# Decoder kernel, first layer: the cross term as two fused VectorE instructions, four one-off jobs on other engines or at other places in their queues, and the first expert pass one tick earlier

## The chip, the cores and the metric

The kernel runs on one Trainium2 chip, on all 8 of its cores. The batch of 128 is split over the cores, 16 sequences of 64 tokens each, and no core needs another. The metric is device microseconds of the slowest core.

## The reference

Two decoder layers. Each adds three blocks to the residual rows `x`. Only the first layer is touched by the change. Cut to what matters:

```python
x = x + L0_attn(layernorm(x))                    # 16 heads of 8, additive mask from phases
x = x + L0_xattn(layernorm(x), ctx, ctx)         # cross term
x = x + L0_ffn(layernorm(x))                     # 8 experts, top 2, and a shared one
x = x + L1_attn(layernorm(x))
x = x + L1_xattn(layernorm(x), ctx, mask)
x = x + L1_ffn(layernorm(x))

def L0_xattn(q, k, v):                           # r_t = 0.9 r_(t-1) + k_t v_t
    kv = swapaxes(k * v, 0, 1)
    _, rs = scan(lambda r, kv_t: (0.9 * r + kv_t,) * 2, zeros, kv)
    return q * swapaxes(rs, 0, 1)

def layernorm(x):
    return (x - mean(x)) / sqrt(var(x) + 1e-5)
```

So the cross term adds `(x - mean) * rstd * r` to each row. The expert block computes `swiglu((xt w1 + b1) * (xt w3 + b3)) w2 + b2` for all 9 experts (the shared one first) and weighs the 8 routed ones with the scores of the two that the gate picks.

## The kernel before

A core has 1,024 tokens, held as NT = 8 row tiles of 128 tokens (`kept_x`). Four tiles (JT = 4) make a half of 512 tokens. The first layer is `first_layer`. Every engine gets its own instruction list, written out by `at_ticks`: each stage is a triple (first tick, number of items, function), and in each tick the stages are called in the order in which they stand in that engine's call. So an engine runs its list strictly in order, and semaphores between the engines decide when each item starts. An item that waits holds everything behind it on its engine.

**Attention.** For row tile i: TensorE makes the scores in tick i (`scores`, L519 and L525), VectorE takes the row maximum (`shift`, L759) and subtracts it (L762), ScalarE takes the exponential (L969), TensorE turns the weights in tick i + 1 (L544), ScalarE copies them out of PSUM (L974), TensorE weighs the values in tick i + 2 (L555). In tick i + 3 VectorE divides by the sums (`normalise`, L767 and L769), TensorE turns the result (L576; from tile 4 on behind the weights of its tick), ScalarE copies it (L987), TensorE projects it (L582), and VectorE adds it to the rows (`residual`, L784), and takes mean and variance for the cross term (L138 and L143 on `one_cln_...`). There is one PSUM pair for the scores, so the scores of tile i + 1 wait until `shift` of tile i is through.

**Cross term.** GpSimd turns the variance into 1/sqrt and a shift (`cross_invert`: L152, L153, L155). One tick later ScalarE applies them (`normalise_cross`, L184 with `one_cln_...` operands). Another tick later, in tick i + 5, VectorE's `cross` multiplies with the context scan `one_rT` (L792), adds to the rows (L794) and measures them again (`one_eln_...`). The context scan itself is made once per half: ScalarE squares (`square_context`, L978), VectorE scans (`run_context`, L779, in ticks 0 and 1), TensorE turns it (L569), ScalarE copies it (L982).

**Front of the experts.** GpSimd inverts the `one_eln` moments (`expert_invert`), ScalarE normalises (`normalise_front`, tick i + 5, `late(5, ...)`), TensorE turns (`turn_front`, L591, `late(6, ...)`), ScalarE copies twice (`front`, L992 and L993), GpSimd takes the low part (`part_rows`, L418). `late` puts tiles 0 to 4 in successive ticks and the rest two ticks further on.

**Expert passes.** A pass is one expert on one half: four groups of three 512-column matmuls (`hidden_products`, L43 to L45), ScalarE adds a bias (`body`, L1016), VectorE multiplies and clamps (`products`, L846, L850, L852), ScalarE takes silu (L1024), VectorE multiplies (L862); three ticks later TensorE multiplies with the down weights (`outputs`, L647). Pass m runs in tick BODY + m, with BODY = 10. The first pass needs the low parts of the first four tiles and the eight copied weight tiles. The gate's products (`gate_logits`, L601) stand in tick LOGITS[0] = 10 ahead of the first pass, and wait for `out_ready` of all eight tiles; VectorE's routing steps hang on them (`route_scores`, `route_pick`, `route_mix`). The weights of an expert are split in a high part by ScalarE (`part_up`, L997) and a low part by GpSimd (L424). In ticks 8 and 9 TensorE runs products whose result nobody reads (`busy_after_scores`, L531, four in a call, two calls in a tick).

**One-off work.** ScalarE copies the values of both halves into `early_vblock` in tick 0 (`values`, L940, four instructions); the keys are spread over eight head masks for each half (`spread_keys`; `BY_DVE`, `BY_ACT` and `BY_POOL` say which engine takes which heads: of the second half VectorE one, ScalarE four (L946), GpSimd three (L398)); GpSimd combines the second layer's latent weights in ticks 2 to 5 (`combine`, the last of them L451 with 128x1024).

The second layer follows behind a barrier of all engines.

## Time and profile before

| what | value |
|---|---|
| runs of the kernel, us | 384.3, 419.5, 382.38 (median 384.3) |
| the profiled execution, us | 382.57 |
| its span from first to last instruction, slowest core, us | 380.8 (core 2; cores 376.6 to 380.8) |
| granted TensorE clock, mean of core 2 | 0.982 |
| first score products | 17.8 us |
| first expert product | 75.3 us |

The first layer takes a bit over 160 us of the span. All times in rows are microseconds from the span's start on core 2 unless marked ns. The granted clock is a share of full speed; 1.00 is 2.4 GHz and 0.5 is 1.2 GHz.

### The profile page before, as it was taken

To read this page: it belongs to the slowest core of one execution; us is meant where nothing else is said; L and a number is where in the kernel's file an instruction comes from. 1 tells how busy PE (TensorE), PEld (TensorE's weight loads), DVE (VectorE), ACT (ScalarE), POOL (GpSimd) and SP (SyncE) were. 2 spreads that over 40 slices of the span, in tenths; PEclk is the share of its full clock that TensorE was granted. 3 is DMA by queue.
4 is the path that set the end of the run, shared out by engine and by line. 5 is a ranking of instruction groups with operands and counts; after the bars stand their busy time and mean duration, and the time that the engine had idled before them with its cause. 6 is when DMAs were issued, how large, how long until landed. Compare 5 with 4: busy or idle time off the path is not lost. (4 is left out here: it accounts for less than half of the span.)

```text
span 380.8 us, 9443 instructions; the slowest of 8 cores (376.6 to 380.8 us)
## 1 busy us (share of the span) xinstructions
PE 339.4 (89%) x3633; PEld 267.5 (70%) x3633; DVE 263.0 (69%) x588; ACT 220.0 (58%) x416; POOL 162.0 (43%) x238
## 2 busy tenths in 40 slices
PE   2878978988999999978899988889999999999994
PEld 0445656766887887554778776867676788988884
DVE  4666687569979887468995459678663468665554
ACT  4976746467797787846568655246756544222220
POOL 5423478643824445558566317629930220000000
PEclk9998988999999999999999999899999999999999
DMA  7700002130000000074000002000301010000000
GB/s 187 233 2 1 3 3 71 75 93 3 0 3 0 3 1 0 3 185 153 3 3 3 0 14 103 2 2 3 114 0 57 0 57 2 2 0 29 0 2 28
DMA packets 4669, 13.69 MB, mean 36 GB/s; under 512 B 1289, under 2 KB 1426, under 8 KB 4370
## 3 DMA queue, kind: packets, MB, share of 16 engines
q1 hardware_dynamic: 4626, 13.10, 11.5%
q8 instruction: 29, 0.48, 0.5%
q14 instruction: 14, 0.11, 0.1%
HBM read 12.57 MB, written 0.52 MB: 34 GB/s over the span
## 5 line engine op out<-in xcount | busy, mean ns | idle before, releaser
L1978 ACT ACTIVATE kept_qT<-two_bank 128x512 f32<-128x512 f32 x32 | 19.0, 598 | 45.5 <-PE two_bank L45 45.4
L1811 DVE TENSOR_TENSOR kept_qT<-two_bank,kept_qT 128x512 f32<-128x512 f32 x32 | 21.8, 690 | 21.8 <-PE two_bank L45 19.8
L436 POOL TENSOR_TENSOR kept_x<-one_key_memory,kept_x 128x512 f32<-128x512 f32 x19 | 25.5, 1340 | 26.1 <-ACT one_key_memory L1016 22.0
L43 PE MATMUL one_bank<-kept_xnT_high,one_up_high 128*128 128x512 f32 x72 | 29.6, 411 | 3.8 <-DVE one_key_memory L846 3.6
L846 DVE SCALAR_TENSOR_TENSOR one_key_memory<-one_bank,one_up_b,one_key_memory 128x512 f32<-128x512 f32 x36 | 26.1, 746 | 9.6 <-ACT one_key_memory L1016 9.4
L1638 PEld LDWEIGHTS two_bank<-two_key_memory,kept_qT 128*128 128x128 f32 x256 | 30.6, 192 | 1.4 <-issue 0.3
L1638 PE MATMUL two_bank<-two_key_memory,kept_qT 128*128 128x128 f32 x256 | 31.1, 275 | 0.2 <-DVE kept_x L1824 0.2
L1016 ACT ACTIVATE one_key_memory<-one_bank,one_up_b 128x512 f32<-128x512 f32 x36 | 24.4, 694 | 9.8 <-PE one_bank L45 8.7
L45 PE MATMUL one_bank<-kept_xnT_high,one_up_low 128*128 128x512 f32 x72 | 28.2, 392 | 0.0
L44 PE MATMUL one_bank<-kept_xnT_low,one_up_high 128*128 128x512 f32 x72 | 28.1, 391 | 0.0
L43 PE MATMUL two_bank<-kept_xnT_high,two_up_high 128*128 128x512 f32 x64 | 26.4, 413 | 0.1
L45 PE MATMUL two_bank<-kept_xnT_high,two_up_low 128*128 128x512 f32 x64 | 25.2, 394 | 0.0
L44 PE MATMUL two_bank<-kept_xnT_low,two_up_high 128*128 128x512 f32 x64 | 25.0, 391 | 0.0
L1038 ACT ACTIVATE one_key_memory<-one_bank,one_cw 128x128 f32<-128x128 f32 x64 | 18.2, 375 | 5.8 <-PE one_bank L647 5.6
L647 PEld LDWEIGHTS one_bank<-one_down_memory,one_key_memory 128*128 128x128 f32 x144 | 18.0, 191 | 2.5 <-issue 0.8
L1347 POOL TENSOR_TENSOR two_e<-two_e,two_inv 128x1024 f32<-128x1024 f32 x8 | 15.2, 1905 | 10.4 <-DVE two_inv L1751 10.4
L1340 POOL TENSOR_TENSOR two_scored<-two_scored,two_top 128x1024 f32<-128x1024 f32 x8 | 15.2, 1903 | 9.7 <-DVE two_top L1744 9.6
L1824 DVE SCALAR_TENSOR_TENSOR kept_x<-two_bank,two_cw,kept_x 128x128 f32<-128x128 f32 x64 | 17.9, 343 | 1.9 <-PE two_bank L1638 1.6
L1315 POOL TENSOR_TENSOR two_scored<-two_scored,two_top 128x1024 f32<-128x1024 f32 x8 | 15.2, 1904 | 8.8 <-DVE two_top L1681 8.6
L647 PE MATMUL one_bank<-one_down_memory,one_key_memory 128*128 128x128 f32 x144 | 19.0, 277 | 0.0
L43 PEld LDWEIGHTS one_bank<-kept_xnT_high,one_up_high 128*128 128x128 f32 x72 | 13.6, 188 | 7.4 <-issue 5.1
L1588 PEld LDWEIGHTS two_bank<-two_wout,two_oT_memory 128*64 128x64 f32 x256 | 13.9, 137 | 3.6 <-issue 3.3
(329 smaller groups left out, 921.6 us busy)
## 6 DMA issues: line engine op xcount, KB each, us to landing
one_up<-in_up SPq DMA_DIRECT2D x3, 768.0 KB, 7.8
two_ao_memory<-in_up SPq DMA_DIRECT2D x4, 512.0 KB, 4.3
two_wout<-in_xout SPq DMA_DIRECT2D x1, 1024.0 KB, 11.8
two_key_memory<-in_down SPq DMA_DIRECT2D x1, 1024.0 KB, 6.4
...
```

The source lines that it names most:

```text
L43: pe.matmul(out, w_high, m_high, start=True, stop=False)
L44: pe.matmul(out, w_high, m_low, start=False, stop=False)
L45: return pe.matmul(out, w_low, m_high, start=False, stop=True)
L436: pool.tensor_tensor(rows, weighed[:, n % RING], rows, ALU.add).then_inc(added, 1)
L647: last = pe.matmul(bank[:, EXPERT_BANK + n % 2, at], hidden[:, m % R, at], down[:, y, :], start=True, stop=True)
L846: dve.scalar_tensor_tensor(out=prod[:, m % R, hf, :], in0=bank[:, H_BANK + 2 * hf + 1, :], scalar=up_b[:, ei, 2 * hf + 1:2 * hf + 2], in1= ...
L1016: act.activation(first[:, m % R, hf, :], bank[:, H_BANK + 2 * hf, :], ACT.Identity, bias=up_b[:, ei, 2 * hf:2 * hf + 1]).then_inc(first_re ...
L1038: last = act.activation(weighed[:, n % RING, j, :], product[:, j, :], ACT.Copy, scale=cw[:, s * JT + j, y:y + 1])
L1638: last = pe.matmul(bank[:, EXPERT_BANK + m % 2, at], hidden[:, m % RING, c, at], down[:, m % E, c, :], start=(c == 0), stop=(c == 1))
L1811: dve.tensor_tensor(hidden[:, m % RING, hf, :], bank[:, H_BANK + 2 * hf + 1, :], first[:, m % RING, hf, :], ALU.mult)\
L1824: last = dve.scalar_tensor_tensor(out=row(t), in0=bank[:, EXPERT_BANK + m % 2, j * P:(j + 1) * P], scalar=cw[:, t, ei:ei + 1], in1=row(t), ...
L1978: act.activation(first[:, m % RING, hf, :], bank[:, H_BANK + 2 * hf, :], ACT.Silu).then_inc(first_ready, 1)
```

## The change

Six edits, all in the first layer.

1. **Cross term.** `residual` ends with a new `cross_centre`: one SCALAR_TENSOR_TENSOR on VectorE, `crossed = (x - mean) * rT`, which needs the mean but not rstd. `cross` begins with a new `cross_add`: `x = crossed * rstd + x`. ScalarE's `normalise_cross` goes, and so do VectorE's multiplication and addition and GpSimd's shift instruction (`invert_only`).
2. **Cross term one tick up.** `cross`, `expert_invert`, `normalise_front`, `turn_front`, `front` and `part_rows` all stand one tick earlier.
3. **Values.** VectorE copies those of the second half (two instructions), ScalarE those of the first.
4. **Keys of the second half.** ScalarE spreads one head in place of four, GpSimd six in place of three.
5. **Context.** ScalarE squares behind the exponential of its tick, no longer ahead of it; VectorE scans in ticks 1 and 2.
6. **Expert passes.** BODY is 9; everything counted from it moves with it. The first gate products stay in tick 10 (`LOGITS = (BODY + 1, BODY + 5)`), now behind the first pass. `busy_after_scores` runs in tick 8 only.

```diff
+    def centre(dve, out, row, by, i, done):
+        dve.wait_ge(moments_done, i + 1)
+        dve.scalar_tensor_tensor(out=out, in0=row, scalar=moments[:, i, 0:1], in1=by, op0=ALU.subtract, op1=ALU.mult).then_inc(done, 1)
+    def add_scaled(dve, row, centred, i, done):
+        dve.wait_ge(shift_done, i + 1)
+        dve.scalar_tensor_tensor(out=row, in0=centred, scalar=rstd[:, i:i + 1], in1=row, op0=ALU.mult, op1=ALU.add).then_inc(done, 1)
...
-        BODY, LATER, ADD_LATER = 10, 3, 4
-        LOGITS = (BODY, BODY + 5)
+        BODY, LATER, ADD_LATER = 9, 3, 4
+        LOGITS = (BODY + 1, BODY + 5)
...
-        BY_DVE, BY_ACT, BY_POOL = (range(0, 4), range(0, 1)), (range(4, 5), range(1, 5)), (range(5, HP), range(5, HP))
+        BY_DVE, BY_ACT, BY_POOL = (range(0, 4), range(0, 1)), (range(4, 5), range(1, 2)), (range(5, HP), range(2, HP))
...
             def residual(i):
...
                 cross_measure(dve, row, i)
+                dve.wait_ge(rT_ready, i // JT + 1)
+                cross_centre(dve, crossed[:, i % 2, :], row(i), rT[:, i, :], i, multiplied)
 
             def cross(i):
-                mid = lambda t: crossed[:, t % 2, :]
-                dve.wait_ge(crossed_ready, i + 1)
-                dve.wait_ge(rT_ready, i // JT + 1)
-                dve.tensor_tensor(mid(i), rT[:, i, :], mid(i), ALU.mult).then_inc(multiplied, 1)
                 dve.wait_ge(multiplied, i + 1)
-                dve.tensor_tensor(row(i), row(i), mid(i), ALU.add).then_inc(x2_ready, 1)
+                cross_add(dve, row(i), crossed[:, i % 2, :], i, x2_ready)
...
-            at_ticks(dve, (3, NT, normalise), *each(LOGITS[:1], route_scores), (BODY, 2 * EX, products), (5, NT, cross), (0, NT, shift),
+            at_ticks(dve, (3, NT, normalise), *each(LOGITS[:1], route_scores), (BODY, 2 * EX, products), (4, NT, cross), (0, NT, shift),
                      (3, NT, residual),
-                     (2, 1, lambda _: spread_keys(1)), (1, 1, bias_row), (0, 2, run_context),
+                     (2, 1, lambda _: spread_keys(1)), (1, 1, bias_row), (1, 2, run_context), (0, 1, lambda _: values(1)),
```

In the places below, `one_cln_...` are the moments and rstd of the cross term's norm, `one_eln_...` those of the experts' norm, `one_r_memory` holds the centred or normalised rows in the middle of the cross term, and `early_angle_memory` the attention's outputs.

VectorE, from the addition of the first row tile's attention output on. Before:

```order
L784 TENSOR_TENSOR kept_x<-one_bank,kept_x 128x128
L138 BN_STATS one_cln_stats<-kept_x 128x6
L143 BN_AGGR one_cln_moments<-one_cln_stats 128x2
L767 RECIPROCAL one_inv<-one_bank 128x16
L769 TENSOR_TENSOR early_angle_memory<-one_bank,one_inv 128x128
L759 TENSOR_REDUCE one_top<-one_bank 128x16
L762 TENSOR_TENSOR early_scored<-one_bank,one_top 128x1024
```

And now:

```order
L811 TENSOR_TENSOR kept_x<-one_bank,kept_x 128x128
L138 BN_STATS one_cln_stats<-kept_x 128x6
L143 BN_AGGR one_cln_moments<-one_cln_stats 128x2
L173 SCALAR_TENSOR_TENSOR one_r_memory<-kept_x,one_cln_moments,one_rT 128x128
L794 RECIPROCAL one_inv<-one_bank 128x16
L796 TENSOR_TENSOR early_angle_memory<-one_bank,one_inv 128x128
L178 SCALAR_TENSOR_TENSOR kept_x<-one_r_memory,one_cln_rstd,kept_x 128x128
L138 BN_STATS one_eln_stats<-kept_x 128x6
L143 BN_AGGR one_eln_moments<-one_eln_stats 128x2
L786 TENSOR_REDUCE one_top<-one_bank 128x16
L789 TENSOR_TENSOR early_scored<-one_bank,one_top 128x1024
```

The fused addition (L178) now stands three instructions behind the moments that its rstd is made from; before, a whole round of the list lay between them.

GpSimd, at the cross term's rstd of the third row tile. Before:

```order
L152 TENSOR_SCALAR one_cln_spread<-one_cln_moments 128x1
L153 TENSOR_TENSOR one_cln_rstd<-one_cln_spread,one_cln_power 128x1
L155 TENSOR_SCALAR one_cln_shift<-one_cln_moments,one_cln_rstd 128x1
L411 TENSOR_TENSOR kept_x<-kept_x,one_brow 128x512
L424 TENSOR_TENSOR one_up_low<-one_up,one_up_high 128x512
L451 TENSOR_TENSOR kept_latent_w<-kept_latent_w 128x1024
```

And now:

```order
L167 TENSOR_SCALAR one_cln_spread<-one_cln_moments 128x1
L168 TENSOR_TENSOR one_cln_rstd<-one_cln_spread,one_cln_power 128x1
L437 TENSOR_TENSOR kept_xnT_low<-kept_xnT,kept_xnT_high 128x128
L430 TENSOR_TENSOR kept_x<-kept_x,one_brow 128x512
L443 TENSOR_TENSOR one_up_low<-one_up,one_up_high 128x512
L470 TENSOR_TENSOR kept_latent_w<-kept_latent_w 128x1024
```

The shift is gone, the first low part of the front moved in, and a wide instruction follows each rstd as before.

TensorE, from the front transpose of the fourth row tile to the first expert product. Before:

```order
L591 MATMUL one_bank<-one_project_w,one_r_memory 128x128
L531 MATMUL one_bank<-kept_same 128x512 x4
L601 MATMUL one_bank<-one_gate,kept_xnT 128x8 x4
L43 MATMUL one_bank<-kept_xnT_high,one_up_high 128x512
```

And now, from the same place, and then from the end of the first pass to the second one's first product:

```order
L610 MATMUL one_bank<-one_project_w,one_r_memory 128x128
L550 MATMUL one_bank<-kept_same 128x512 x4
L43 MATMUL one_bank<-kept_xnT_high,one_up_high 128x512
...
L595 MATMUL one_bank<-one_project_w,early_angle_memory 128x128
L601 MATMUL one_bank<-one_project_w,early_angle_memory 128x128
L574 MATMUL one_bank<-early_vblock,early_pt_memory 64x18 x16
L610 MATMUL one_bank<-one_project_w,one_r_memory 128x128
L620 MATMUL one_bank<-one_gate,kept_xnT 128x8 x4
L43 MATMUL one_bank<-kept_xnT_high,one_up_high 128x512
```

The last weighing of values (L574) and the gate's products (L620) now stand between the first and the second pass.

## Rows read from the trace of the kernel before

**Rows 1.** The page: busy time of each engine, its share of the span, instructions.
```profile
PE 339.4 (89%) x3633; PEld 267.5 (70%) x3633; DVE 263.0 (69%) x588; ACT 220.0 (58%) x416; POOL 162.0 (43%) x238
```
**Rows 2.** By stretch: bounds, length, PE, PEld, DVE, ACT, POOL busy, clock, DMA.
```profile
22.50:39.04 16.54, 13.22 (x113) 8.00 (x109) 10.65 (x13) 12.49 (x19) 4.35 (x4) 0.90 0.01 1
39.04:63.32 24.28, 19.86 (x250) 14.45 (x250) 18.38 (x41) 14.35 (x25) 16.75 (x31) 0.93 0.01 2
63.32:75.32 12.00, 11.15 (x105) 8.93 (x105) 6.76 (x24) 6.69 (x17) 8.58 (x19) 0.86 0.35 116
75.32:94.43 19.11, 16.02 (x76) 12.59 (x76) 15.04 (x49) 12.61 (x27) 7.25 (x20) 1.00 0.16 48
```
**Rows 3.** Timeline, ticks 0 to 2: start, length, engine, line, tiles, [idle before].
```profile
22.03 2.60 ACT L940 ACTIVATE early_vblock<-one_bank 64x512 f32<-64x512 f32 x4 [0.46 <-PE one_bank L502]
...
23.81 0.73 PE L525 MATMUL one_bank<-one_mask_parts,kept_same 128*128 128x512 f32 x2
...
25.32 1.23 DVE L779 TENSOR_TENSOR_SCAN one_r_memory<-one_decay,one_r_memory 128x512 f32<-128x512 f32 x1 [2.81 <-ACT one_r_memory L978]
...
26.46 1.20 DVE L759 TENSOR_REDUCE one_top<-one_bank 128x16 f32<-128x1024 f32 x1
...
31.83 1.23 DVE L759 TENSOR_REDUCE one_top<-one_bank 128x16 f32<-128x1024 f32 x1 [1.58 <-PE one_bank L525]
```
**Rows 4.** Timeline of VectorE, one round of its list (ticks 7 and 8).
```profile
58.08 0.23 DVE L767 RECIPROCAL one_inv<-one_bank 128x16 f32<-128x16 f32 x1
...
59.67 0.29 DVE L792 TENSOR_TENSOR one_r_memory<-one_rT,one_r_memory 128x128 f32<-128x128 f32 x1 [1.03 <-ACT one_r_memory L184]
...
60.87 1.19 DVE L759 TENSOR_REDUCE one_top<-one_bank 128x16 f32<-128x1024 f32 x1
...
63.24 0.28 DVE L784 TENSOR_TENSOR kept_x<-one_bank,kept_x 128x128 f32<-128x128 f32 x1
...
64.09 0.23 DVE L767 RECIPROCAL one_inv<-one_bank 128x16 f32<-128x16 f32 x1
```
**Rows 5.** Timeline of VectorE and GpSimd: rstd, what follows, an addition beside it.
```profile
47.20 1.27 POOL L424 TENSOR_TENSOR one_up_low<-one_up,one_up_high 128x512 fp32r<-128x512 f32 x1
47.23 1.40 DVE L794 TENSOR_TENSOR kept_x<-kept_x,one_r_memory 128x128 f32<-128x128 f32 x1
...
52.31 0.18 DVE L143 BATCH_NORM_AGGREGATE one_cln_moments<-one_cln_stats 128x2 f32<-128x6 f32 x1
...
53.06 0.56 POOL L153 TENSOR_TENSOR one_cln_rstd<-one_cln_spread,one_cln_power 128x1 f32<-128x1 f32 x1 [0.18 <-POOL one_cln_spread L152]
...
56.60 2.36 POOL L451 TENSOR_TENSOR kept_latent_w<-kept_latent_w 128x1024 f32<-128x1024 f32 x1
```
**Rows 6.** Timeline of TensorE: unread products, gate, first expert product.
```profile
63.38 2.00 PE L531 MATMUL one_bank<-kept_same 128*128 128x512 f32 x4 [0.49 <-DVE early_scored L762]
...
73.20 1.17 PE L531 MATMUL one_bank<-kept_same 128*128 128x512 f32 x4
...
74.43 1.03 PE L601 MATMUL one_bank<-one_gate,kept_xnT 128*128 128x8 f32 x8
...
75.32 0.48 PE L43 MATMUL one_bank<-kept_xnT_high,one_up_high 128*128 128x512 f32 x1
```
**Rows 7.** Timeline of VectorE in the first expert passes.
```profile
77.22 0.75 DVE L846 SCALAR_TENSOR_TENSOR one_key_memory<-one_bank,one_up_b,one_key_memory 128x512 f32<-128x512 f32 x1 [1.24 <-ACT one_key_memory L1016]
79.13 0.75 DVE L846 SCALAR_TENSOR_TENSOR one_key_memory<-one_bank,one_up_b,one_key_memory 128x512 f32<-128x512 f32 x1 [1.16 <-ACT one_key_memory L1016]
...
92.90 1.62 DVE L846 SCALAR_TENSOR_TENSOR one_key_memory<-one_bank,one_up_b,one_key_memory 128x512 f32<-128x512 f32 x2
...
96.40 0.95 DVE L862 SCALAR_TENSOR_TENSOR one_key_memory<-one_key_memory 128x512 f32<-128x512 f32 x1
```
**Rows 8.** Columns as in rows 2: a stretch of TensorE's lower clock.
```profile
63.38:66.80 3.42, 3.42 (x12) 2.93 (x13) 2.07 (x8) 2.65 (x6) 2.97 (x8) 0.52 0.74 218
```
**Rows 9.** The eight additions as a group: busy, mean ns of one, idle before.
```profile
L794 DVE TENSOR_TENSOR kept_x<-kept_x,one_r_memory 128x128 f32<-128x128 f32 x8 | 4.5, 568 | 0.3
```

44 lines of the change are left out of this document (28 added, 16 removed).

## Prediction

> **What bounds the kernel now.** I read the page first. TensorE is busy for 89% of the span [rows 1], but that is a mean over stages. I then cut the first layer where the list of instructions turns: ticks 0 to 3, ticks 4 to 7, the two ticks without scores, and the first four expert passes [rows 2]. In the first three TensorE's granted clock is 0.86 to 0.93 although the shares look high: it is slower there, not fuller. Between 75.32 and 94.43 TensorE is busy 16.0 of 19.1 us and VectorE 15.0, and VectorE sets the pace. From 94.43 on products stand back to back on TensorE and the order is no longer touched. So what the change is worth is how much earlier the product at 94.43 starts. Behind it everything is the same and shifts along.
>
> In ticks 4 to 7 the loop is VectorE's. One round of its list, 58.08 to 64.09, is 6.01 us [rows 4]: division 0.56, a wait of 1.03 for ScalarE's normalised rows, multiplication, addition and moments 1.20, maximum and subtraction 2.37, residual and moments 0.85. Of these 4.98 are work.
>
> **Ticks 0 to 3.** Four values copies hold ScalarE from 22.03 for 2.60 us, then comes the square, and VectorE's scan waits 2.81 for it [rows 3]. The scores of tile 1 were complete at 24.54 (23.81 + 0.73), the reduction began at 26.46. In the change VectorE's free time takes two copies (by the 0.65 of ScalarE's, 1.3 us, done about 24.2), the scan stands a tick later, and the reduction begins at about 24.55: 1.9 gained. In tick 2 the reduction began at 31.83 after waiting 1.58 for scores made in a stretch of low clock; with less idle time in front of it I take 1.0 there. The scan moved out of tick 0 comes back in tick 2 (1.23), partly beside TensorE: 0.3 lost. ScalarE's three key spreads cost VectorE nothing before, and GpSimd's three more end far ahead of the scores of tile 4, their only reader. Together 2.6 gained; the bounds are 1.5 (clock unchanged) and 3.5.
>
> **Ticks 4 to 7.** The same count of VectorE instructions remains: two SCALAR_TENSOR_TENSOR for a multiplication and an addition, at the same 0.29 each (the nearest rows; the trace shows no such form at 128x128 from SBUF alone). Four rounds of 4.98 are 19.9. The wait for ScalarE goes. What is late next is rstd: from the moments at 52.31 to its end at 53.62 it takes 1.3 us [rows 5], and VectorE now has only centring (0.3) and the division (0.56) in between, so it arrives after 1.0 and waits 0.3 in each round. Then comes the port. At 47.23 an addition that began 0.03 behind GpSimd's L424 took 1.40 in place of 0.29 and ended with it [rows 5]. Now VectorE wakes just as GpSimd, behind rstd, goes on to its next wide instruction without a wait. I take GpSimd as first. The instructions behind the four rstd are one of 256 columns (0.7), L424 (1.3), and twice the low part of 128 columns (0.5). That makes the first three rounds longer by 0.9, 1.4 and 0.6.
>
> A rule of the Trainium skill bears on this (SBUF — State Buffer, Who interferes with whom): a VectorE instruction with two SBUF inputs contends with a GpSimd instruction that reads SBUF, and the later one waits to the end. By that rule fusing doesn't free the addition, since both new forms read two SBUF tensors; were they exempt, this stretch would come to 24.0. The row of the same form at 96.40, 0.95 us [rows 7], points the same way, but shows less than a full block.
>
> The fourth round is the worst. Behind the rstd of tile 2 GpSimd has the low part (0.5), an addition of 512 columns and one of the L424 form (1.3 each), and L451 with 2.36 [rows 5]: 5.4 us. Then it owes the experts' norm (1.3) and the next rstd (0.8), together 7.5, and VectorE's round is 5.7. With the low part behind it that is 2.6 more. Sum: 19.9 + 0.9 + 1.4 + 0.6 + 2.6 = 25.4 against 24.28: 1.1 lost. The bounds are 23.9 (GpSimd never first) and 27.
>
> **To the first expert product.** Before, 12.00 us lie between the last subtraction and L43 at 75.32 [rows 2]. The gate's products ahead of L43 (75.32 − 74.43 = 0.9 [rows 6]) go behind it, and of the two ticks that make up the other 11.1 one goes, with eight unread products. That leaves 5.6: 6.4 gained. At this point the change would be 2.6 − 1.1 + 6.4 = 7.9 ahead, at 67.4. The first pass also needs eight weight tiles copied and the first weights split; both run off the path and keep their ticks, ahead of it. No DMA is moved. SP's list is the same, and the two loads that wait for work of this layer wait for GpSimd's split and for the key spreads, which don't come later.
>
> **What is given back.** VectorE's list from L43 to the products of the fourth pass is 92.90 − 75.32 = 17.58 [rows 7]. Into it move one division (0.56), one residual with centring (0.85 + 0.3): 1.7. The gate's products wait for the last division, which stands behind the products of pass 0 on VectorE. TensorE, with passes 1 and on queued behind that wait, stands for 2 us. VectorE then waits 0.9 for the gate's products and 1.9 more (77.22 − 75.32) for pass 1, less 0.4 of routing: 2.4. The second product of pass 1 comes by TensorE's pace with 1.16 idle as at 79.13, which pass 1 did not have before, and silu's first use costs about 0.5. Sum 5.8, VectorE 17.6 to 23.4. At the product now at 94.43 TensorE had 0.6 of its own work in the way, which it no longer has: 5.3 given back.
>
> **Sum.** 2.6 − 1.1 + 6.4 − 5.3 = 2.6 us earlier. The profiled execution took 382.57 with a span of 380.8 (1.8 around it), so 380.0. The median of the runs shown, 384.3, is 1.7 above the profiled execution, and the lowest run, 382.38, at it; for that spread I put the time a little up, at 380.2.
>
> **Rivals.**
> 1. *The tick is kept.* If the port and the long GpSimd instruction cost little and VectorE's idle time in the first passes (2.4 + 1.16) turns out hidden, the 7.9 us remain almost whole: 382.6 − 7.9 = 374.7. For it speaks that VectorE is idle 5.2 of 12.0 us before 75.32 [rows 2]; against it that the gate's products now wait for a division which stands behind a whole pass.
> 2. *GpSimd becomes the bound of the attention.* If the centrings are held as well, by a wide instruction of 1.3 in two of the rounds, the 2.6 us are gone: 382.6. For it: 1.40 against 0.29 [rows 5]. Against it: the eight additions before have a mean of 568 ns [rows 9], so they lost 2.2 us together, two whole holds.
> 3. *Slower: TensorE's clock falls before the first pass.* The unread products of a tick are gone, and TensorE stands for 2 us between passes 0 and 1. Four 512-column products took 2.00 at a granted clock of 0.52, which is the 1.2 GHz level, and 1.17 at full clock [rows 6, 8]: 0.21 each. Passes 0 and 1 have 15 such products each: 3.1 us for a pass, 6.3 for both. With both passes slow: 380.0 + 6.3 = 386.3, slower than before. It decides from 2.6 us on, twelve products at the lower clock. Against it: TensorE is nearly full in the ticks just ahead.
> 4. *The change doesn't start the passes earlier*, because GpSimd's low part of the fourth tile is late. It would give 382. It stands first in GpSimd's tick, and nothing holds it beyond the round already counted.
>
> **How the numbers follow.** Forecast 0.62, rival 1 0.13, rival 2 with 4 0.15, rival 3 0.10. By the bounds of the terms the likeliest case alone runs from 377.5 to 382.5. To hold 8 in 10 I go to 375.5 toward rival 1 and to 385.0 toward rivals 2 and 3. 2% is 7.7 us here, about what a measurement of this kernel can tell from no change. From 384.3 faster by more needs under 376.6: most of rival 1 and little else, 0.12. Slower by more needs 392: 0.02.
>
> **What would show it.** Right: the first expert product near 67.4 (65.5 to 69); the addition L178 over 1 us long in some rounds, starting just behind a GpSimd instruction; a VectorE wait of 1 to 2 us for the cross term's rstd behind L470; TensorE idle about 2 us ahead of the gate's products; the fifth pass at 91 to 93. Wrong: a first product above 71, additions all at 0.3, no idle time ahead of the gate's products, or a granted clock below 0.9 in the first two passes.

## The result, and the profile after

| kernel | time, us | runs |
|---|---|---|
| before | 382.88 (380.92 to 419.5) | 6 |
| changed | 388.26 (387.4 to 389.03) | 6 |

The ratio is 1.0146, 95% interval 1.012 to 1.0173. The forecast was 380.2 with a range of 375.5 to 385.0: the sign was wrong and the time lies outside the range. In the profiled execution the changed kernel's slowest core is core 0 with a span of 385.6 us (the eight cores 381.8 to 385.6, before 376.6 to 380.8).

The stretches of [rows 2], cut at the same instructions, on core 0 of the changed kernel (bounds, length, busy PE, PEld, DVE, ACT, POOL, granted clock, DMA):

```profile
22.91:36.47 13.56, 12.68 (x145) 8.07 (x140) 12.04 (x16) 9.93 (x14) 6.36 (x7) 1.00 0.01 3
36.47:61.75 25.28, 19.23 (x219) 13.20 (x217) 20.60 (x45) 13.59 (x24) 18.17 (x34) 0.91 0.01 2
61.75:70.70 8.95, 8.53 (x52) 6.95 (x53) 4.09 (x15) 4.44 (x10) 3.24 (x7) 0.50 0.47 155
70.70:98.56 27.86, 22.08 (x118) 17.37 (x117) 15.96 (x53) 12.90 (x27) 9.91 (x22) 0.88 0.10 33
```

Ticks 0 to 3 take 13.56 against 16.54 (3.0 gained, forecast 2.6), ticks 4 to 7 take 25.28 against 24.28 (1.0 lost, forecast 1.1). In these two numbers the forecast holds. The next stretch is 8.95 where 5.6 was forecast, with the clock at 0.50 all through it; and from the first expert product to the fifth pass it is 27.86 where 24.4 was forecast (19.1 + 5.3), at 0.88.

But core 2 of before, from which the forecast was read, had a lowered clock in the first three stretches. On core 7 of before, which kept full clock in the first, third and fourth, the same cuts give:

```profile
23.00:38.04 15.04, 11.28 (x109) 6.83 (x104) 10.64 (x12) 12.06 (x19) 4.36 (x4) 1.00 0.01 2
38.04:62.75 24.71, 20.28 (x252) 13.92 (x252) 18.41 (x41) 14.86 (x25) 16.77 (x31) 0.93 0.01 2
62.75:73.17 10.42, 9.42 (x105) 7.63 (x105) 5.80 (x23) 6.58 (x17) 8.26 (x19) 1.00 0.39 134
73.17:92.23 19.06, 15.99 (x76) 12.59 (x76) 15.05 (x49) 12.61 (x27) 7.50 (x20) 1.00 0.15 48
```

Against this core the change gains 1.5 in ticks 0 to 3 and not 3.0, and loses 0.6 in ticks 4 to 7.

The timeline of core 0 at the places named in the prediction, and further on at the sixth pass:

```profile
44.29 1.26 POOL L443 TENSOR_TENSOR one_up_low<-one_up,one_up_high 128x512 fp32r<-128x512 f32 x1
44.43 1.28 DVE L178 SCALAR_TENSOR_TENSOR kept_x<-one_r_memory,one_cln_rstd,kept_x 128x128 f32<-128x128 f32 x1 [0.29 <-POOL one_cln_rstd L168]
...
53.61 2.37 POOL L470 TENSOR_TENSOR kept_latent_w<-kept_latent_w 128x1024 f32<-128x1024 f32 x1
...
55.27 0.86 DVE L173 SCALAR_TENSOR_TENSOR one_r_memory<-kept_x,one_cln_moments,one_rT 128x128 f32<-128x128 f32 x1
...
58.26 0.47 DVE L178 SCALAR_TENSOR_TENSOR kept_x<-one_r_memory,one_cln_rstd,kept_x 128x128 f32<-128x128 f32 x1 [1.64 <-POOL one_cln_rstd L168]
...
61.80 2.08 PE L550 MATMUL one_bank<-kept_same 128*128 128x512 f32 x4 [1.96 <-DVE early_scored L789]
...
70.70 0.63 PE L43 MATMUL one_bank<-kept_xnT_high,one_up_high 128*128 128x512 f32 x1
...
80.28 1.29 PE L620 MATMUL one_bank<-one_gate,kept_xnT 128*128 128x8 f32 x8 [2.13 <-DVE early_angle_memory L796]
...
88.64 0.49 PE L601 MATMUL one_bank<-one_project_w,early_angle_memory 128*128 128x128 f32 x2 [2.09 <-ACT early_angle_memory L1007]
...
103.03 1.30 POOL L455 TENSOR_TENSOR kept_x<-one_key_memory,kept_x 128x512 f32<-128x512 f32 x1
103.18 1.43 DVE L875 TENSOR_SCALAR one_key_memory<-one_key_memory 128x512 f32<-128x512 f32 x1
104.53 1.52 DVE L877 TENSOR_SCALAR one_key_memory<-one_key_memory 128x512 f32<-128x512 f32 x1
```

The reader is to see three pauses of about 2 us on TensorE: 1.96 behind tick 7, where VectorE's last round waited 1.64 for the rstd that queued behind GpSimd's addition of 1,024 columns; 2.13 ahead of the gate's products; and 2.09 ahead of the projection of tile 7's attention outputs (L601), for ScalarE's copy of them. The second is 2.13 or 2.14 on all eight cores; the first is 1.96 on cores 0, 3, 6 and 7 and 0.9 to 1.1 on the other four. Behind the first pause four unread products take 2.08 [rows 6: 1.17 at full clock], and the first expert product 0.63 in place of 0.48 [rows 6]. The fifth pass starts at 98.56, before at 94.43.

In what follows, positions are counted on each core from the start of its first score products (17.82 on core 2 before, 18.23 on core 0 after), since the cores start up to 2.7 us apart. In part of the executions, and on some chips in most, the four cores of one die or all eight ran at a lower clock and took longer; such cores are left out in what follows (those read in a profile are named in brackets), and a ratio is given only where enough other executions are left. "First" is the first expert product, "fifth" and "last" the starts of the fifth and the eighteenth pass; each is the lowest and highest over the cores of the profiled execution. "Lower" counts cores whose granted clock was under 0.95 somewhere from 60 to 90 us.

| run | first | fifth | last | lower | time against before (95%) |
|---|---|---|---|---|---|
| before | 54.4-57.6 | 73.5-76.7 | 126.3-129.5 | 2 of 8 | |
| changed | 50.2-52.5 | 77.4-81.5 | 131.6-135.6 | 8 of 8 | 1.0146 (1.012-1.0173) |
| e1, tick back (4-7) | 58.0-59.0 | 79.7-80.1 | 132.4-132.8 | 4 of 4 | |
| e2, one-off work (4-7) | 52.4-52.8 | 71.5-71.9 | 124.3-124.7 | 0 of 4 | |
| e3, both filled (4-7) | 48.8-49.2 | 73.9-74.5 | 128.0-129.7 | 1 of 4 | |
| e4, combine later (4-7) | 47.1-47.5 | 73.5-76.1 | 128.1-130.2 | 4 of 4 | |
| e5, before less four | 54.3-57.5 | 73.4-78.3 | 126.2-131.1 | 6 of 8 | 1.0042 (1.0016-1.0068) |
| e6, filled and combine | 48.1-49.3 | 72.8-74.1 | 126.9-129.6 | 0 of 8 | 1.0057 (1.0031-1.0083) |
| e7, tick back, filled | 55.8-57.3 | 76.5-79.3 | 129.2-132.1 | 8 of 8 | 1.0107 (1.008-1.0135) |
| e8, and combine | 54.8-57.2 | 74.4-78.2 | 127.2-131.0 | 7 of 8 | 1.0115 (1.0075-1.0154) |
| e9, as e2 | 52.4-56.4 | 71.5-75.5 | 124.3-128.2 | 3 of 8 | 0.9975 (0.9945-1.0005) |
| e10, low part later | 52.5-53.9 | 72.1-73.5 | 124.9-126.2 | 0 of 8 | 0.9969 (0.9946-0.9992) |
| e11, gate behind two | 47.8-49.3 | 72.4-75.3 | 130.9-135.0 | 4 of 8 | none taken |
| e12, before, filled | 55.6-57.6 | 74.7-76.6 | 127.5-129.4 | 0 of 8 | 1.0047 (1.0022-1.0073) |
| e13, first pause filled (0, 1, 4-7) | 49.1-49.3 | 75.5-78.0 | 129.6-132.2 | 6 of 6 | |
| e14, second pause filled (4-7) | 50.2-52.5 | 74.9-79.6 | 129.0-135.3 | 4 of 4 | |
| e15, as e3 | 48.8-49.3 | 73.9-74.9 | 128.0-130.1 | 4 of 8 | |
| e16, low part, no fill | 52.1-52.4 | 71.7-72.2 | 124.4-124.9 | 0 of 8 | |
| e17, as e16 | 52.1-53.4 | 71.7-73.0 | 124.4-125.8 | 3 of 8 | 0.9914 (0.9883-0.9946) |
| e18, e9 and combine | 53.9-61.1 | 76.3-85.9 | 129.1-138.6 | 8 of 8 | none taken |

### The profile page after: what moved, and what is told of

Its sections match the earlier page's. It is cut to its first block and busy times, and to the rows that moved or that the text cites. A ratio compares the mean times of both kernels' runs of the same rounds, so it can differ in the third digit from the quotient of the medians.

```text
span 385.6 us, 9413 instructions; the slowest of 8 cores (381.8 to 385.6 us)
## 1 busy us (share of the span) xinstructions
PE 341.6 (89%) x3625; PEld 269.1 (70%) x3625; DVE 266.5 (69%) x590; ACT 214.3 (56%) x403; POOL 161.1 (42%) x233
## 5 line engine op out<-in xcount | busy, mean ns | idle before, releaser
L43 PE MATMUL one_bank<-kept_xnT_high,one_up_high 128*128 128x512 f32 x72 | 30.5, 424 | 3.4 <-DVE one_key_memory L871 3.2
L45 PE MATMUL one_bank<-kept_xnT_high,one_up_low 128*128 128x512 f32 x72 | 29.2, 405 | 0.0
L44 PE MATMUL one_bank<-kept_xnT_low,one_up_high 128*128 128x512 f32 x72 | 29.1, 404 | 0.0
L887 DVE SCALAR_TENSOR_TENSOR one_key_memory<-one_key_memory 128x512 f32<-128x512 f32 x18 | 14.7, 819 | 2.9 <-ACT one_key_memory L1044 2.9
```

The lines of the kernel that those rows point to most:

```text
L43: pe.matmul(out, w_high, m_high, start=True, stop=False)
L44: pe.matmul(out, w_high, m_low, start=False, stop=False)
L45: return pe.matmul(out, w_low, m_high, start=False, stop=True)
```

## The experiments

Theory 1: the changed kernel's pauses on TensorE pull its granted clock down in tick 8 and in passes 0 to 2, and that turns the small gain into a loss (rival 3 of the prediction). Theory 2: VectorE's list, the held additions and GpSimd's queue make the loss, and the clock goes down beside it.

### e1 and e2: the two halves of the change

e1 undoes edit 6 in the changed kernel:

```diff
-        BODY, LATER, ADD_LATER = 9, 3, 4
-        LOGITS = (BODY + 1, BODY + 5)
+        BODY, LATER, ADD_LATER = 10, 3, 4
+        LOGITS = (BODY, BODY + 5)
```

> The changed kernel with the first expert pass back on tick 10 and the first gate's products ahead of it, as before; the fusion and the shared-out one-off work stay. Theory 1 (TensorE's granted clock): the stretch of idle time of about 2 us behind tick 7 stays, so the clock may fall in tick 8, but two ticks with twelve unread products lie between it and the first pass and no pause of 2 us follows the pass; passes 0 and 1 run their products at 0.39 us. Time: what ticks 0 to 3 gained (2.6 to 3.0) less what ticks 4 to 7 lost (1.1): 1.5 to 2 under before, about 381. Theory 2 (the long round behind GpSimd's 128x1024 addition and the held additions are themselves the loss, the clock is beside the point): the round is unchanged here, so the time stays at 386 or above.

Measured: the first product at 58.0 to 59.0, later than in any other run but e18, and the last pass at 132.4 to 132.8. My expectation under theory 1 failed in one point: the clock came back to full in the two ticks, but fell again ahead of pass 0. By the windows of core 6 (columns as above) it was at the lower level twice:

```profile
60.00:65.00 5.00, 3.04 (x10) 2.55 (x11) 4.18 (x11) 2.29 (x5) 2.98 (x8) 0.52 0.71 190
...
75.00:80.00 5.00, 4.30 (x14) 3.84 (x15) 0.91 (x5) 0.92 (x2) 2.58 (x5) 0.50 0.00 0
```

Over all executions the median span of the cores read is 383.6 us, before on the same chip 378.1. That is the time that theory 2 named, but with the clock low as well, so e1 doesn't decide between them. What it shows is that fusing the cross term loses by itself as it is laid out here, without the passes moved up.

e2 puts only edits 3 to 5 into the kernel before:

```diff
-        BY_DVE, BY_ACT, BY_POOL = (range(0, 4), range(0, 1)), (range(4, 5), range(1, 5)), (range(5, HP), range(5, HP))
+        BY_DVE, BY_ACT, BY_POOL = (range(0, 4), range(0, 1)), (range(4, 5), range(1, 2)), (range(5, HP), range(2, HP))
...
-                     (2, 1, lambda _: spread_keys(1)), (1, 1, bias_row), (0, 2, run_context),
+                     (2, 1, lambda _: spread_keys(1)), (1, 1, bias_row), (1, 2, run_context), (0, 1, lambda _: values(1)),
```

> The kernel before with the one-off work alone shared out anew (values of tile 1 on VectorE, square and scan later, three key spreads on GpSimd). Both theories agree that ticks 0 to 3 gain 2.6 to 3.0 us. If nothing behind takes it back, the time is 380 (2.6 to 3 under before). If a later tick waits for something with its own time (weights from a DMA, GpSimd's queue), the gain is gone before the first expert product and the time stays at 383.

Measured: first product at 52.4 to 52.8, last pass at 124.3 to 124.7, against 54.4 and 126.3 on the cores of before that kept full clock. That is 1.9 to 2.0 gained and kept, less than the 2.6 to 3.0 expected; against core 2 of before, 4.8. By stretches 1.5 of it come in ticks 0 to 3 and 0.5 in ticks 4 to 7. The edits also keep a fall away: in ticks 0 to 3 the clock is 1.00 on every core of every profile that has them, and 0.90 on four of eight cores of before.

### e3 and e4: filling the pauses, shortening one

e3 adds products that nobody reads in the two pauses that wait for VectorE:

```diff
+            def busy_ahead(_):
+                pe.wait_ge(pt_ready, NT - 1)
+                stay_busy(PT_BANK, 8)
...
+                if s == 0:
+                    pe.wait_ge(first_ready, 1)
+                    stay_busy(H_BANK, 9)
...
-                     (ASK, 2, ...), (NT, BODY - NT, busy_after_scores))
+                     (ASK, 2, ...), (NT - 1, 1, busy_ahead), (NT, BODY - NT, busy_after_scores))
```

> The changed kernel with unread products in TensorE's two stretches of idle time: eight behind tick 7's last output product, ahead of the last scores-bound work, and nine behind the first pass, ahead of the first gate's products. Nothing else moves, and TensorE waits at both places for a division anyway. Theory 1: the granted clock of 60 to 90 us goes from 0.5 to 0.9 up to 0.95 or more, the products of passes 0 and 1 take 0.39 in place of 0.6 us, and the fifth pass starts 5 to 6 us earlier, near 93: time 382 to 383. Theory 2: the clock rises but VectorE and its waits set the first passes; the fifth pass stays within 1.5 us of 98.6, time 387 to 388.

e4 moves only GpSimd's last `combine` (L470) out of tick 5:

```diff
-                     ... (COMBINE, len(COMBINED), combine))
+                     ... (COMBINE, 3, combine), (BODY, 1, lambda _: combine(3)))
```

> The changed kernel with GpSimd's 128x1024 addition (2.37 us at 53.6, in front of the norms of tick 7) moved to tick 9. Both theories: the wait of 1.64 us for the cross term's rstd in the last round shrinks to about 0.3, and the last division ends 1.3 us earlier. Theory 1: with the pause behind tick 7 below 1 us the clock doesn't fall there, pass 0 runs at full clock, and only the pause behind pass 0 remains: 1.3 + 3.1 or more, time 384 or less. Theory 2: 1.3 us alone, time 387.

Measured: e3 brings the fifth pass to 73.9 at best, where the changed kernel has 77.4 on its best core and 80.3 on core 0; e4 brings the first product to 47.1 to 47.5, about 1.7 ahead of e3, but its clock falls in pass 1 on all four cores and the fifth pass is at 73.5 to 76.1. Both go with theory 1. The last pass, at best 128.0 in e3 and 128.1 in e4, is still 1.7 behind the cores of before at full clock. Core 5 of e3 shows the changed order at full clock, cut as above:

```profile
22.51:36.05 13.54, 12.65 (x143) 8.06 (x140) 12.02 (x15) 9.92 (x14) 6.36 (x7) 1.00 0.01 3
36.05:61.34 25.29, 21.09 (x227) 14.21 (x225) 20.62 (x46) 13.59 (x24) 18.17 (x34) 0.93 0.04 7
61.34:67.02 5.68, 5.02 (x52) 3.69 (x52) 4.02 (x16) 4.45 (x10) 3.01 (x5) 1.00 0.59 221
67.02:91.75 24.73, 21.05 (x127) 16.61 (x127) 15.98 (x53) 12.84 (x28) 10.19 (x23) 1.00 0.11 37
```

### e13, e14 and e15: which pause costs what

e13 has only the first of e3's two edits, e14 only the second, e15 is e3 again beside them.

> The changed kernel with the eight unread products behind tick 7 alone; the pause ahead of the first gate's products stays. Theory 1: full clock in tick 8 and pass 0 (first product 49.2 us from the first scores against 50.2 to 52.5), but the pause of 2 us behind pass 0 leaves the clock near 0.5 to 0.7 in passes 1 and 2: fifth pass at 76 to 77 (77.5 to 81.5 in the changed kernel, 73.9 with both filled), time 386. Theory 2 (one pause starts it all): with this one filled the clock stays up through passes 1 and 2 as well, fifth pass at 74, time as with both.

> The changed kernel with the nine unread products ahead of the first gate's products alone; the pause behind tick 7 stays. Theory 1: the first product stays at 50.2 to 52.5, pass 0 partly at the lower clock, passes 1 and 2 at full clock: fifth pass at 75 to 77, time 385 to 386. Theory 2: the clock that fell behind tick 7 stays down whatever follows; fifth pass at 78 or later, time 388.

> The changed kernel with both pauses filled, the edit of the third run, so that the whole of it is timed beside the two halves. Theory 1: fifth pass at 73.9 on every core, last pass at 128.0 to 129.7, time 384 to 385, that is 3.5 to 4.5 under the changed kernel and 1.5 to 2.5 above before. Theory 2 (clock beside the point): 387 to 388.

The windows of one core each, 60 to 90 us, the changed kernel first:

```profile
60.00:70.00 10.00, 7.83 (x51) 6.48 (x52) 5.81 (x17) 4.24 (x10) 3.65 (x8) 0.52 0.42 139
70.00:80.00 10.00, 7.78 (x54) 5.83 (x52) 4.27 (x13) 2.78 (x7) 4.52 (x11) 0.80 0.00 0
80.00:90.00 10.00, 7.63 (x31) 6.21 (x32) 4.04 (x12) 4.66 (x9) 2.24 (x4) 0.83 0.00 1
```

e13, core 0, the pause behind tick 7 filled:

```profile
60.00:70.00 10.00, 9.30 (x78) 6.92 (x76) 6.37 (x18) 5.05 (x12) 6.08 (x14) 1.00 0.37 139
70.00:80.00 10.00, 7.49 (x61) 5.98 (x60) 5.34 (x16) 2.79 (x7) 4.94 (x9) 0.89 0.00 0
80.00:90.00 10.00, 7.92 (x28) 6.07 (x26) 5.87 (x21) 4.94 (x8) 1.81 (x5) 0.77 0.29 86
```

e14, core 4, the pause ahead of the gate's products filled:

```profile
60.00:70.00 10.00, 8.22 (x52) 6.68 (x53) 5.41 (x17) 4.44 (x10) 3.67 (x7) 0.50 0.38 139
70.00:80.00 10.00, 9.63 (x64) 7.33 (x62) 4.41 (x13) 2.59 (x6) 4.47 (x11) 0.81 0.00 0
80.00:90.00 10.00, 7.91 (x34) 6.31 (x35) 5.53 (x18) 5.27 (x9) 3.40 (x8) 0.87 0.19 59
```

e15, core 1, both filled:

```profile
60.00:70.00 10.00, 9.30 (x71) 6.90 (x70) 5.88 (x18) 5.52 (x12) 6.25 (x13) 1.00 0.40 139
70.00:80.00 10.00, 9.39 (x73) 7.15 (x71) 5.22 (x17) 3.32 (x8) 3.88 (x8) 1.00 0.01 2
80.00:90.00 10.00, 7.23 (x32) 5.77 (x33) 8.55 (x31) 6.66 (x14) 2.02 (x7) 1.00 0.27 90
```

Each filled pause keeps the clock up in the stretch behind it and leaves the other fall where it was. The pause behind tick 7 costs 1.1 to 3.3 us up to the first product (50.2 to 52.5 against 49.1 to 49.3), the pause behind pass 0 another 1.6 to 4.1 up to the fifth pass (75.5 to 78.0 in e13 against 73.9 at full clock). With the second alone filled (e14) two of the four cores read start the fifth pass at 74.9 and 75.0, as theory 1 said, and two at 79.5 and 79.6, where the first fall lasted through pass 0. With both filled (e15) four cores are at 73.9 to 74.0 and four at 74.4 to 74.9: on these the clock fell behind the third pause, of 2.09, which nothing fills and which is the same on all eight. Theory 2, by which the clock is beside the point, is refuted for the 3.6 to 7.6 us between the changed kernel's cores and e15's at full clock.

The times go with it. The median span of the cores read, over all executions, is 377.8 to 378.1 before, 384.6 in the changed kernel, 382.4 in e14, 382.2 in e13, and 379.6 and 379.8 in e3 and e15. So 4.8 of the 6.7 us come back with both pauses filled. Whole times are few: one of e15, 385.11 us, and two of e13, 386.34 and 386.70, beside 382.14 to 383.92 of before, close to what theory 1 gave (384 to 385, and 386).

### e5 and e12: the clock in the kernel before

e5 leaves four of the unread products out of the kernel before, e12 adds the eight of e13 to it:

```diff
-                     ... (NT, BODY - NT, busy_after_scores))
+                     ... (NT, BODY - NT - 1, busy_after_scores))      # e5
+                     ... (NT - 1, 1, busy_ahead), (NT, BODY - NT, busy_after_scores))      # e12
```

> The kernel before with its four unread products of tick 9 left out, nothing else. TensorE then stands still for about 2.2 us (four products, 1.17 us, and what lay beside them) ahead of the first gate's products and pass 0, with no other work added or moved. Theory 1 (clock): the granted clock is near 0.5 in pass 0 and perhaps pass 1, whose products take 0.6 us in place of 0.39; the last pass of the first layer starts 2 to 6 us later, counted from the first scores (before: 129.4). Theory 2 (VectorE, the port and GpSimd's queue make the loss of the change; the clock is beside the point): nothing moves, 129.4.

> The kernel before with eight unread products behind tick 7's last products, nothing else. Theory 1 (clock): the cores whose granted clock was 0.8 from 60 to 70 us (2 and 3 in the profile) keep 1.0 there, all eight have the first expert product 54.4 to 56.2 us after the first scores, and the time is 1 to 3 us lower. Theory 2: the clock's falls come where they come; eight products more in TensorE's list cost 0 to 1 us.

e5: the pause was shorter than I had put it (0.53 idle on core 1, 0.99 on core 2), and the clock fell in pass 0 on three of eight cores (1, 3 and 5), which then took 6.9 to 7.1 us for that pass in place of 4.5. Cores 0 and 7 had the same idle time of 0.53 and kept full clock. The other three that the table counts fell at 63 to 68 us, ahead of the edit's place, as cores 2 and 3 of before do. The time rose by 0.4%. Theory 1's mechanism, but not on every core.

e12: theory 1 was right on the clock and wrong on the time. No core was under full clock from 60 to 90 us, but the products stand in tick 8's way: on core 0 the stretch of unread products is 3.00 us long where it was 1.20, and the first product comes at 56.0 where it came at 54.7. The time rose by 0.5%, where theory 1 had 1 to 3 us less. So here such products cost more than the clock that they kept.

```profile
62.48 3.00 PE L531 MATMUL one_bank<-kept_same 128*128 128x512 f32 x12
```

### e6 and e11: what is given back at full clock

e6 is e3 with e4's edit.

> The changed kernel with both repairs: unread products in the two pauses, and GpSimd's 128x1024 addition at tick 9. Counted from the first scores, the first expert product was at 49.2 with the products alone and at 47.3 with the addition moved alone; the last pass started at 128.0 and 128.1 to 130.2. Theory 1: the two add up, first product at 47.3, full clock in passes 0 and 1, last pass at 126.3 to 126.8. Theory 2: the pass behind the first waits for VectorE's last division and route anyway, and GpSimd's addition in tick 9 holds the low parts: last pass at 128 or later.

Measured: no core under full clock from 60 to 90 us, first product at 48.1 to 49.3, fifth pass at 72.8 to 74.1, last at 126.9 to 129.6. With the clock out of it the changed order is level with before at the fifth pass (73.5 on before's cores at full clock) and behind it at the last (126.3). The repairs of e3 and e4 don't add up: no core has its last pass at the 126.3 to 126.8 of theory 1, six of eight have it at 128 or later, as theory 2 said. The time is 0.57% above before, 0.9% below the changed kernel. What stops the passes is seen in e15 on core 1:

```profile
72.75 2.31 PE L550 MATMUL one_bank<-kept_same 128*128 128x512 f32 x9
75.04 1.06 PE L627 MATMUL one_bank<-one_gate,kept_xnT 128*128 128x8 f32 x8
75.95 0.48 PE L43 MATMUL one_bank<-kept_xnT_high,one_up_high 128*128 128x512 f32 x1
...
79.71 1.28 ACT L1051 ACT_TABLE_LOAD   x1
...
81.54 0.26 ACT L1014 ACTIVATE early_angle_memory<-one_bank 128x128 f32<-128x128 f32 x1
...
81.85 0.49 PE L605 MATMUL one_bank<-one_project_w,early_angle_memory 128*128 128x128 f32 x2 [2.09 <-ACT early_angle_memory L1014]
```

The pause ahead of the gate's products is now full of work that nobody reads, and pass 1 still starts 8.9 us behind pass 0; then TensorE waits 2.09 for ScalarE's copy of tile 7's outputs. In ScalarE's list that copy (L1014) now stands behind the first silu and its table load of 1.28.

e11 puts the gate's products of e6 behind pass 1:

```diff
-        LOGITS = (BODY + 1, BODY + 5)
+        LOGITS = (BODY + 2, BODY + 5)
```

> The changed kernel with both pauses filled and the addition moved, and the first gate's products one tick later still, behind pass 1 in place of pass 0. In the profile without that, 8.9 us lie between the first products of passes 0 and 1, 6.1 between those of 1 and 2, and the fifth pass starts at 72.8 to 74.1 from the first scores, no earlier than before at full clock (73.4 to 73.8). Theory 1 (what is given back is TensorE's wait for the last division, with the passes queued behind it): 2 to 4 us come back, pass 1 at 4.5 to 6 behind pass 0, the fifth pass at 70 to 72. Theory 2 (VectorE's list is the bound of the first five passes): the wait only moves, fifth pass at 73 or later.

Measured: pass 1 starts 5.7 us behind pass 0 (8.9 in e6), so 3.2 come back as theory 1 said, but the next step takes 9.1 to 10.8 (6.1), the fifth pass is no earlier, and the one behind it 9.3 to 9.5 later (4.2). There TensorE waits for the routing weights that the gate's products had fed too late. Core 0:

```profile
99.45 1.02 PE L633 MATMUL one_bank<-one_project_w,one_cw 128*9 128x128 f32 x4 [3.96 <-DVE one_cw L868]
```

The fifth pass is at 73 or later on seven of eight cores (72.4 on one), as theory 2 said: the wait only moves, and dearer ones follow it. Theory 2's reason, VectorE's list as the bound, isn't shown by that. The one time that can be used is 390.22 us.

### e7, e8, e10, e16, e17: what the fusion costs

e7 is e1 with e13's eight products, e8 adds e4's edit (with BODY back at 10 it puts the addition at tick 10, not 9), e10 also puts GpSimd's low part of the fourth tile back to tick 9, and e16 is e10 without the eight products:

```diff
-            at_ticks(pool, (5 + JT - 1, 1, lambda _: part_rows(JT - 1)), (4, NT, lambda i: expert_invert(pool, i)),
+            at_ticks(pool, (6 + JT - 1, 1, lambda _: part_rows(JT - 1)), (4, NT, lambda i: expert_invert(pool, i)),
```

> The changed kernel with the first pass back on tick 10 and eight unread products in the pause behind tick 7's products. Without them the first expert product came 59.0 us after the first scores (clock 0.5 in tick 8 and in pass 0), with the one-off work alone in the kernel before 52.75. Theory 1: with the pause filled the clock stays at 1.0 and the first product is at 54 to 55, so the fusion alone costs 1 to 2 us (the longer rounds of ticks 4 to 7) and the last pass starts at 126 to 127. Theory 2: the long round itself is the loss: first product at 57 or later.

> As the run with the tick back and the pause filled, and GpSimd's 128x1024 addition at tick 9 as well: all that the fusion cost in the last round is taken away. Theory 1: first product at 52.5 to 53.5 after the first scores, last pass at 124.5 to 125.5, level with the one-off work alone (124.6): the fusion then neither gains nor loses. Theory 2: the fusion's held additions (0.73, 1.28, 0.47 in place of 0.29) still cost 1.4: last pass at 126 or later.

> As the run with the tick back, the pause filled and the addition moved, with GpSimd's low part of the fourth tile at tick 9 again in place of tick 8. There it stands ahead of the cross term's rstd and waits for ScalarE's copy; VectorE's addition of tick 8 waited 2.8 us behind it. Theory 1: that wait goes, the first expert product comes at 51.5 to 52.5 after the first scores, the clock stays at 1.0 in passes 0 and 1, and the last pass starts at 123.5 to 124.5, so that the fusion gains 0.5 to 1 us against the one-off work alone. Theory 2: the fusion costs in itself; first product at 54 or later.

Both e7 and e8 missed theory 1's numbers: the first product came at 55.8 and 54.8 at best (54 to 55 and 52.5 to 53.5 expected), and the clock fell in pass 0 on nearly all cores. GpSimd's and VectorE's timeline of e8, core 0, shows a wait that I had left out of every expectation so far (e8's last pass, 127.2 or later, is in theory 2's range, but by this wait and not by the held additions that theory 2 named):

```profile
66.01 0.46 POOL L437 TENSOR_TENSOR kept_xnT_low<-kept_xnT,kept_xnT_high 128x128 fp32r<-128x128 f32 x1 [2.23 <-ACT kept_xnT L1017]
...
68.11 0.55 POOL L168 TENSOR_TENSOR one_cln_rstd<-one_cln_spread,one_cln_power 128x1 f32<-128x1 f32 x1
...
68.77 1.28 DVE L178 SCALAR_TENSOR_TENSOR kept_x<-one_r_memory,one_cln_rstd,kept_x 128x128 f32<-128x128 f32 x1 [2.79 <-POOL one_cln_rstd L168]
```

The low part stands ahead of the rstd in GpSimd's list and waits 2.23 for ScalarE; VectorE waits 2.79 behind both. With the low part a tick later (e10) that wait is 0.29, the first product comes at 52.5 to 53.9, and no core falls under full clock from 60 to 90 us. The time is 0.3% under before, with the interval just under 1. Against the 51.5 to 52.5 and 123.5 to 124.5 expected, the first product and the last pass (124.9 to 126.2) came at the end of the range or later. e16 leaves the eight unread products out, since in e12 they had delayed tick 8, and e17 is the same kernel once more:

> The fused kernel with the pass on tick 10, the addition moved and the low part at tick 9, without the eight unread products, which delayed the first product from about 51.5 to 52.7 us after the first scores. Theory 1: no pause over 1 us is left behind tick 7, the clock stays at 1.0 from 60 us on in most cores, first product at 51 to 52, last pass at 123.5 to 124.5, time 380 or a little under, 1.5 to 2.5 under before. Theory 2 (it needs the products): the clock falls in tick 8 or pass 0 on several cores and the time is 383 or more.

> The same kernel as in the sixteenth run (fused, pass on tick 10, addition and low part moved, no unread product added), timed again. In its profile no core fell below full clock from 60 to 240 us, the last pass started at 124.4 to 124.9 from the first scores on all eight cores, and the slowest core's span was 377.0 against 380.8 before. Theory 1: 379 to 380, 2 to 3 us under before, outside the interval of no change. Theory 2 (that profile was a lucky execution): within 1 us of before.

e16's profile has the first product at 52.1 to 52.4, 0.1 to 0.4 later than expected, and a slowest span of 377.0 us. e17 took 378.71 us (377.51 to 379.72, six runs) beside 382.47 of before, ratio 0.9914, interval 0.9883 to 0.9946. That is faster than before by 0.9%, a little more than theory 1's 379 to 380; no other version gained as much. Core 1 of e17, the addition of tick 8 and later the moved one of GpSimd:

```profile
65.81 1.30 DVE L178 SCALAR_TENSOR_TENSOR kept_x<-one_r_memory,one_cln_rstd,kept_x 128x128 f32<-128x128 f32 x1 [0.30 <-POOL one_cln_rstd L168]
...
79.06 2.37 POOL L470 TENSOR_TENSOR kept_latent_w<-kept_latent_w 128x1024 f32<-128x1024 f32 x1
...
80.96 0.75 DVE L875 TENSOR_SCALAR one_key_memory<-one_key_memory 128x512 f32<-128x512 f32 x1
```

### e9 and e18: the same without the fusion

e9 is e2 again, to have its time.

> The kernel before with the one-off work alone shared out anew, the same edit as in the second run, so that the whole of it is timed against before. On four cores of the second run the first expert product came 52.4 to 52.8 us after the first scores and the last pass at 124.3 to 124.7, with no core below full clock between 60 and 230 us; in the profile of before the eight cores split, 54.4 to 54.7 at full clock there and 56.2 to 57.6 on the four whose clock fell. Theory 1: 1.9 us is the work itself, and 3 more on the slowest core is the clock: time 4 to 6 us under before, 377 to 378.5. Theory 2 (the clock falls somewhere on some core in any case, and the slowest core hides the gain): 1 to 2 us under before.

Measured: 0.9975, interval 0.9945 to 1.0005, about 1 us and not theory 1's 4 to 6, and not clear of no change. Three more of the twelve executions, of 385.2 to 385.9 us, aren't in the ratio; in each the slowest core had a mean clock of 0.968. Five cores had their first product at 52.4 to 52.8 as expected, but cores 1 and 2 fell to 0.50 in 65 to 70 us and came at 56.4. The pause ahead of them, 1.11 us, was the same on core 0, which kept its clock. So theory 2 was nearer in this: over eight cores some core falls in many executions, and the slowest one hides most of the gain.

e18 is e9 with e4's edit:

> The same without the fusion: the kernel before with the one-off work shared out anew and GpSimd's 128x1024 addition at tick 10. It tells what the fusion itself is worth once nothing stands in its way. Theory 1 (the fusion takes about 1 us from the rounds of ticks 4 to 7, of which 0.7 is lost again in pass 1): first product at 52.0 to 52.8 from the first scores, last pass at 124.0 to 124.6, so that both kernels are level within 0.5 us, and the difference between their times is what the clock does on the slowest core. Theory 2 (the fusion gains in full): last pass at 125.3 or later here, 1 us behind the fused kernel.

Measured: neither. The passes are far later, with the last at 129.1 to 138.6, and the two times that can be used are 385.94 and 391.21 us. Core 1, which kept its clock up to 85 us:

```profile
56.78 1.32 POOL L424 TENSOR_TENSOR one_up_low<-one_up,one_up_high 128x512 fp32r<-128x512 f32 x1
57.01 1.24 DVE L802 TENSOR_TENSOR kept_x<-kept_x,one_r_memory 128x128 f32<-128x128 f32 x1
...
81.14 2.40 POOL L451 TENSOR_TENSOR kept_latent_w<-kept_latent_w 128x1024 f32<-128x1024 f32 x1
81.55 2.28 DVE L858 TENSOR_SCALAR one_key_memory<-one_key_memory 128x512 f32<-128x512 f32 x1
```

Two things went wrong. With the long addition gone from tick 5, GpSimd reaches its next wide instruction just as VectorE adds: 1.24 where e9 has 0.29, and the last round is 7.1 us long where it was 6.0. And the addition of 1,024 columns, which did little harm in e17 (it began at 79.06, and held one instruction for 0.3), here began 0.41 ahead of VectorE's clamp and held it for 2.28 in place of 0.41; TensorE then stood 3.32 and the clock fell in pass 3 or 4 on seven cores. The step from the third to the fourth pass is 7.1 us in place of 5.2. As a control for the fusion e18 is spoiled by that. What remains is e16 beside e2 and e9: 124.4 to 124.9 against 124.3 to 124.7 at full clock. The fusion, together with the two moves on GpSimd, neither gains nor loses there: it gains 0.7 in ticks 4 to 7 (23.45 against 24.18), and gives back 0.4 up to the first product and 0.5 in the first four passes. What it is worth without those moves stays open. e17's lead in time over e9 goes with the clock of the slowest cores: over all executions no core of 48 in e17 has a mean granted clock under 0.986, in e9 43 of 96 have. Which wait of e9 brings the clock down more often was not tested.

## Why the prediction was wrong

- **Ticks 0 to 3** (2.6 gained): 3.0 by core 0 against core 2, but the agreement is partly luck. Core 2 of before had a granted clock of 0.90 there; against core 7, at full clock, the work gains 1.5 (15.04 to 13.54), the bound that the prediction gave for "clock unchanged". The other 1.5 are a fall of the clock that the new order avoids.
- **Ticks 4 to 7** (1.1 lost): 1.0 by core 2, 0.6 by core 7. The parts are as forecast: additions of 0.73, 1.28 and 0.47 in place of 0.29, waits of about 0.3 for the rstd, and one wait of 1.64 behind the addition of 1,024 columns (forecast 2.6 with the low part in it). One centring was held too (0.86 beside L470), the mechanism of rival 2. The Trainium skill's rule that I had weighed (SBUF — State Buffer, Who interferes with whom), a second SBUF input meets GpSimd's read, agrees: 1.28 beside 1.26. (The 24.0 given for additions that nothing holds doesn't follow from the terms: 19.9 + 0.9 + 2.6 is 23.4.)
- **To the first expert product** (6.4 gained): mis-sized, 3.0 measured. The 5.6 that I had put for the stretch is right at full clock (5.68 in e3). But the 12.00 of before that I took it from came from core 2, whose clock was 0.86 there; on core 7 the same stretch is 10.42. So at full clock 4.7 are gained, and in the changed kernel 3.3 of them went to the clock at 0.50.
- **What is given back** (5.3; 5.8 less 0.6 is 5.2): 5.6 at full clock (24.7 for four passes in e3, against 19.1). The size is right, the working only in part: e11, which takes the wait ahead of the gate's products away, has 3.2 of it back at pass 1, but the pause of 2.09 for ScalarE's copy is in no term. In the changed kernel 8.8 are given back; what is left of the first fall and the second one add the rest.
- **Behind the fifth pass** ("everything is the same and shifts along"): failed by 1.2. The sixth pass takes 5.8 us from start to start, before 4.6; it is 5.8 in every profile with the first pass on tick 9 and the gate's products behind pass 0, and 4.5 to 4.6 on the cores read of every one with it on tick 10. In the rows above two of VectorE's clamps take 1.43 and 1.52 beside GpSimd's instructions; before, only one of a pair did. The order of each engine is the same, but GpSimd's work now meets another part of VectorE's. That these holds make the whole 1.2 was not tested. The rule on one-input instructions of VectorE (the Trainium skill, SBUF — State Buffer, Who interferes with whom: `tensor_scalar` may run in a mode that takes the port shared with GpSimd) fits that and e18's 2.28.
- **Rival 3** named the mechanism, at a chance of 0.10. The step that failed is its "against": "TensorE is nearly full in the ticks just ahead". That read a mean of the kernel before, whereas the prediction's own steps put a longer last round (2.6 more of wait) directly ahead of tick 8, took out eight unread products, and left TensorE standing 2 us behind pass 0. It had counted the pauses and put at nothing what they do to the clock, although [rows 8] showed 0.52 behind an idle time of only 0.49 on core 2. The clock then cost 6.4 us at the fifth pass (80.3 on core 0 against 73.9 in e3; 3.6 to 7.6 over the cores). That this is so near the 6.3 of the rival is luck: it priced slow products in passes 0 and 1, while 3.3 of the 6.4 fell ahead of the first expert product. It gave 386.3; the median is 388.26.
- **Rival 4** was put aside with "nothing holds it". In the kernels with the pass on tick 10 GpSimd's low part was held by ScalarE, as e8 and e10 show, and with it VectorE.

Of the signs that the prediction named, the wait behind L470, the held additions and the idle time ahead of the gate's products came. The first product (70.70) and the fifth pass (98.56) missed their ranges, and the clock below 0.9 in the first two passes was on its list of what would show it wrong.

By core 0 against core 2 of before: 3.0 gained, 1.0 lost, 3.0 gained, 8.8 lost and 0.4 later from the start make 4.1 at the fifth pass; with the 1.2 behind it 5.3, and the medians differ by 5.4 (the two profiled executions by 4.8). At full clock, core 5 of e3 against core 7 of before (both at 0.93 in ticks 4 to 7), the same four stretches are 1.5 gained, 0.6 lost, 4.7 gained and 5.7 lost: 0 in place of the 2.6 that were forecast. So even without the falls nothing was to be won against a core that kept its clock. With the 1.2 behind the fifth pass and up to 0.4 from the start the changed order is 1.7 behind before at the last pass. Beside e2, which has the one-off work alone, the fusion and the earlier tick lose 2.4 us at the fifth pass and 3.7 at the last, at full clock.
